# Splitting fp32 projections into fp32r heads and remainders in the front of an attention and expert layer

**Profile.** One profiled execution on the slowest core, in us unless ns is written; L12 is line 12 of the kernel. 1 busy time (PEld: TensorE's weight loads), 2 busy tenths in 40 slices (PEclk: granted clock), 3 DMA queues, 4 the chain that ended last, 5 costly groups with the idle time before them and its releaser, 6 DMA issues.

```text
span 336.3 us, 6109 instructions
## 1 busy us (share of the span) xinstructions
PE 321.4 (96%) x2016; PEld 176.2 (52%) x2017; DVE 250.5 (74%) x311; ACT 216.7 (64%) x359; POOL 147.1 (44%) x144
## 2 busy tenths in 40 slices
PE   6899999979999999999999999999997999999994
PEld 2464465533343333333333332227885888888882
DVE  6456489988999999899999997466973665756123
ACT  1384213266888888888889889996674666675200
POOL 7207974516874040250704004334958653543062
PEclk9999999999999999999999999999999999999999
DMA  7933907349290495400022000845111111111044
GB/s 208 289 120 135 178 10 246 85 158 188 51 251 18 157 423 186 179 3 1 2 92 99 4 1 3 312 174 156 31 49 38 55 47 47 58 43 40 20 114 148
DMA packets 19591, 37.14 MB, mean 110 GB/s; under 512 B 4421, under 2 KB 11973, under 8 KB 18405
## 3 DMA queue, kind: packets, MB, share of 16 engines
q1 hardware_dynamic: 15312, 30.03, 28.3%
q0 software_dynamic: 1264, 4.06, 4.1%
q10 hardware_dynamic: 2992, 2.75, 2.7%
HBM read 26.39 MB, written 10.22 MB: 109 GB/s over the span
## 4 chain that ended last, share of the span: by engine, by line
PE 77%; DVE 8%; issue 6%; POOL 4%; DMA 2%; ACT 1%; ACTq 1%; POOLq 1%; DVEq 0%
PE ps L1242 20%; PE ps L1234 20%; PE ps L1076 7%; PE ps L1350 6%; PE ps L1139 5%; DVE negmax L659 4%; PE ps L1335 4%; PE ps L1337 3%; PE ps L1332 3%; POOL work L1038 2%; PE ps L1344 1%; DMA work<-sorted_y,dest_i 1%; PE ps L1118 1%; PE ps L1302 1%; PE ps L1063 1%
## 5 line engine op out<-in xcount | busy, mean ns | idle before, releaser
L659 DVE TENSOR_REDUCE negmax<-ps 128x1 f32<-128x1024 f32 x128 | 152.8, 1220 | 20.0 <-PE ps L1139 19.6
L1139 PE MATMUL ps<-stacks 48*128 48x512 f32 x256 | 85.4, 445 | 2.3 <-DVE negmax L659 2.2
L1234 PE MATMUL ps<-stacks 50*128 50x512 f32 x256 | 84.8, 449 | 0.4 <-ACT probs L529 0.4
L535 ACT ACTIVATE probs<-ps 128x512 f32<-128x512 f32 x136 | 73.4, 598 | 13.1 <-PE ps L1234 9.7
L1234 PEld LDWEIGHTS ps<-stacks 50*128 50x128 f32 x256 | 35.8, 184 | 57.3 <-ACT probs L535 26.9
L1242 PE MATMUL ps<-probs,v_ones 128*32 128x256 f32 (+1 forms) x568 | 51.8, 436 | 0.0
L1013 POOL TENSOR_TENSOR staged<-arena,staged 128x1024 fp32r<-128x1024 f32 x15 | 36.5, 2436 | 30.5 <-ACT staged L563 30.5
L1139 PEld LDWEIGHTS ps<-stacks 48*128 48x128 f32 x256 | 35.3, 184 | 14.2 <-DVE negmax L659 9.9
L535 ACT ACTIVATE resid<-ps 128x512 f32<-128x512 f32 x68 | 36.9, 599 | 7.5 <-PE ps L1234 6.6
L563 ACT CAST staged<-arena 128x1024 fp32r x30 | 31.2, 1045 | 13.7 <-PE ps L1337 13.6
L1076 PE MATMUL ps<-work 128*128 128x512 f32 x64 | 33.4, 639 | 1.0 <-ACT probs L517 0.9
(11 more groups left out here) (148 smaller groups left out, 412.7 us busy)
## 6 DMA issues: line engine op xcount, KB each, us to landing
arena<-gate_up SPq DMA_DIRECT2D x8, 1024.0 KB, 6.7
arena<-down SPq DMA_DIRECT2D x8, 512.0 KB, 7.9
parts_k<-parts SPq DMA_DIRECT2D x8, 256.0 KB
parts_q<-parts SPq DMA_DIRECT2D x8, 256.0 KB
sorted_x<-den POOLq DMA_DIRECT2D x1, 1920.0 KB, 8.4
tile_x<-sorted_x SPq DMA_DIRECT2D x15, 128.0 KB, 2.0
sorted_y<-probs ACTq DMA_DIRECT2D x15, 128.0 KB, 1.7
stacks<-parts_k SPq DMA_DIRECT2D x6, 256.0 KB, 4.4
```

The lines of the kernel that those rows point to most:

```text
L535: nc.scalar.activation(probs_of[step % 3][:, j, :], ps[:, ring_bank(e), :], ACT.Exp, scale=HD ** -0.5).then_inc(ring_read, 1)
L659: nc.vector.tensor_reduce(negmax[:, c, side, 4 * jj + qt:4 * jj + qt + 1], ps[:, 2 + 2 * (i % 2):4 + 2 * (i % 2), :], AX.XY, ALU.max, nega ...
L1139: last = pe.matmul(ps[:, 2 + 2 * (n % 2) + kh, :], q_stack[rows, g, c, jj, qt * P:(qt + 1) * P], k_stack[rows, g, jj, kh * HALF:(kh + 1) * ...
L1234: pe.matmul(ps[:, ring_bank(e), :], k_stack[rows, g, j % SLOTS, kt * P:(kt + 1) * P], q_stack[rows, g, c, j % SLOTS, :], start=True, stop= ...
```

**Old kernel.**

| what | value |
|---|---|
| time, median of 3 (lowest to highest) | 339.63 us (339.54 to 342.29) |
| profiled execution: time, span | 338.1 us, 336.3 us |
| TensorE busy in the span | 321.4 us (96%) |
| VectorE busy | 250.5 us (74%) |
| ScalarE busy | 216.7 us (64%) |
| GpSimd busy | 147.1 us (44%) |
| granted TensorE clock, every stretch | 1.00 |
| 25 to 46 us: TensorE, VectorE, ScalarE, GpSimd busy | 21.00, 12.94, 6.90, 17.91 us |
| 46 to 60 us: the same | 13.30, 13.79, 3.40, 7.15 us |
| 60 to 70 us: the same | 9.15, 8.76, 4.19, 5.39 us |
| 85 to 205 us (steps): the same | 119.93, 114.28, 104.16, 39.14 us |

**Computes.**

```python
xn = _layernorm(x)                          # x: 1024 tokens x 256
# attention: 16 heads of 16
q_lat, kv_lat = xn @ Wq_down.T + bq_down, xn @ Wkv_down.T + bkv_down
q_half, k_half = q_lat @ Wq_up.T + bq_up, kv_lat @ Wk_up.T + bk_up
q = concatenate([q_half, rotary(q_half)]);  k = concatenate([k_half, rotary(k_half)])
v = kv_lat @ Wv_up.T + bv_up
attn = softmax(q @ k.T / sqrt(16)) @ v
a = attn @ Wo.T + bo
# experts: shared, and the top 1 of 8 (512 wide)
shared = silu(xn @ shared_gate_w) * (xn @ shared_up_w) @ shared_down_w
logits = xn @ router_w.T                    # each token goes to its best expert
xr = xn * sigmoid(top logit)
routed = (up(xr) * silu(gate(xr))) @ down[expert]
out = x + a + shared + routed
```

**Change tried.** The normalised tokens leave PSUM as an fp32r head (ScalarE copies) and an fp32r remainder (VectorE subtracts the head from PSUM). The latent weights (ScalarE and GpSimd) and the shared expert's gate and up weights (VectorE, in two halves) are split likewise, and each of these fp32 products becomes three fp32r products. The router's fp32 products are laid on four strips of 32 columns, and summed over halves of the features by four small products against a doubled identity. Routing stands earlier: logits after 10 maxima, ranks after 14, the tile table within the first 26 instead of after 29. Values are copied out of PSUM by ScalarE without bias; the value bias is multiplied with the output weights late in attention, and added to the output bias. 30 shared products instead of 28 stand before the steps, the last two in step 0. The remainders of q and k for the later heads are stored after the second set of row maxima has been loaded. The split of F over partitions is now chunk by chunk, for the shared down weights too.

```diff
         attn = work[:, 4 * T:6 * T].rearrange("p (r t) -> p r t", r=2)
-        x_t = work[:, 4 * T:6 * T].rearrange("p (k t) -> p k t", k=KH)
         sgu = work[:, 2 * T:4 * T].rearrange("p (k n) -> p k n", k=KH)
+        x_head = [nc.alloc_sbuf_tensor_at(f"x_head{c}", [P, KH, HALF], F32R, offset=(resid_at, den_at + 4 * T)[c]) for c in range(2)]
+        x_low = nc.alloc_sbuf_tensor_at("x_low", [P, KH, T], F32R, offset=work_at + 4 * 4 * T)
+        gate_head = nc.alloc_sbuf_tensor_at("gate_head", [P, KF, KH, P], F32R, offset=resid_at + 4 * T)
+        up_head = nc.alloc_sbuf_tensor_at("up_head", [P, KF, KH, P], F32R, offset=den_at)
+        sgu_head = (gate_head, up_head)
+        sgu_low = nc.alloc_sbuf_tensor_at("sgu_low", [P, KH, GU], F32R, offset=work_at + 4 * 2 * T)
...
-            store_parts(4, 1)
+            sp.wait_ge(vb_turned, 32)
+            for r in range(2):
+                sp.dma_start(v_bias[:, r:r + 1], bias_dram[r].unsqueeze(1)).then_inc(vb_in, 16)
             negmax_load(0, 0, 0)
-            for n in range(5, 8):
+            negmax_load(1, 0, 1)
+            for n in range(4, 8):
                 store_parts(n, 1)
...
-            act.dma_start(v_wt, v_w).then_inc(vw_in, 16)
-            act.dma_start(v_bias, v_b.partition_broadcast(P)).then_inc(vw_in, 16)
...
-            for hf in range(2):
-                act.wait_ge(xt_psum, 2 * hf + 1)
-                nc.scalar.copy(x_t[:, 0, hf * HALF:(hf + 1) * HALF], ps[:, 2 * hf, :]).then_inc(xt_ready_a, 1)
-            act.wait_ge(latw_in, 32)
+            act.wait_ge(latw_in, 16)
+            nc.scalar.copy(lat_parts[:, 0, :, :], lat_wt).then_inc(lat_head_ready, 1)
             for c in range(2):
+                for k in range(KH):
+                    act.wait_ge(xt_psum, 2 * c + k + 1)
+                    nc.scalar.copy(x_head[c][:, k, :], ps[:, 2 * c + k, :]).then_inc(x_head_ready, 1)
...
+            def v_copy(t):
+                act.wait_ge(v_psum, t // 2 * 2 + 2)
+                if t == 0:
+                    act.wait_ge(ones_ready, 2)
+                    act.wait_ge(ones_in, 32)
+                for r in range(2):
+                    nc.scalar.copy(v_ones[:, r::2, t, :, r * HD:(r + 1) * HD],
+                                   ps[:, 7, (t % 2) * H:(t % 2) * H + H].rearrange("p (g r j d) -> p g r j d", r=2, j=GH, d=HD)[:, :, r]).then_inc(v_ready, 1)
...
             act.wait_ge(top_ready, 1)
             nc.scalar.activation(esc[:, :], top, ACT.Exp, scale=-1.0).then_inc(esc_ready, 1)
+            late_up(6)
...
-            for hf in range(2):
-                dve.wait_ge(xt_psum, 2 * hf + 2)
-                nc.vector.tensor_copy(x_t[:, 1, hf * HALF:(hf + 1) * HALF], ps[:, 2 * hf + 1, :]).then_inc(xt_ready_v, 1)
+            for c in range(2):
+                for k in range(KH):
+                    dve.wait_ge(x_head_ready, 2 * c + k + 1)
+                    nc.vector.tensor_tensor(x_low[:, k, c * HALF:(c + 1) * HALF], ps[:, 2 * c + k, :], x_head[c][:, k, :].bitcast(F32),
+                                            ALU.subtract).then_inc(x_low_ready, 1)
...
+            def split_shared(a):
+                for w in range(2):
+                    head = sgu_head[w][:, a:a + 2, :, :]
+                    nc.vector.tensor_copy(head, sgu_rows(sgu, w, a)).then_inc(sgu_heads, 1)
+                    dve.wait_ge(sgu_heads, a + w + 1)
+                    nc.vector.tensor_tensor(sgu_rows(sgu_low, w, a), sgu_rows(sgu, w, a), head.bitcast(F32), ALU.subtract).then_inc(sgu_lows, 1)
+
+            dve.wait_ge(sgu_in, 16)
+            split_shared(0)
...
+                front_pair(n)
+            dve.wait_ge(lg_psum, 4)
+            nc.vector.tensor_copy(lg.rearrange("p (c t) e -> p t c e", c=2), ps[:, 6, 0:NT * E].rearrange("p (t c e) -> p t c e", c=2, e=E)).then_inc(lg_ready, 1)
             dve.wait_ge(lg_ready, 1)
             nc.vector.tensor_reduce(top, lg, AX.X, ALU.max).then_inc(top_ready, 1)
             dve.wait_ge(top_ready, 1)
             route(nc.vector.tensor_tensor(pick, lg, top.unsqueeze(2).to_broadcast([P, NT, E]), ALU.is_equal))
...
+            front_pair(10)
             route(nc.vector.tensor_tensor(pick2, pick, weight_of, ALU.mult))
             route(nc.vector.tensor_reduce(pickmax, pick2, AX.X, ALU.max))
-            for n in range(14, 16):
-                row_max(n, 0, n)
-            v_out(4)
-            v_out(5)
+            route(nc.vector.tensor_tensor(onehot, pick2, pickmax.unsqueeze(2).to_broadcast([P, NT, E]), ALU.is_equal))
+            nc.vector.tensor_copy(onehot_bf, onehot.rearrange("p t e -> p (t e)")).then_inc(onehot_ready, 1)
+            front_pair(12)
+            dve.wait_ge(rank_psum, 1)
+            nc.vector.tensor_copy(ranks.rearrange("p a t e -> p (a t e)"), ps[:, 6, H:H + 2 * NT * E]).then_inc(ranks_ready, 1)
+            front_pair(14)
...
+            front_pair(16)
+            front_pair(18)
+            front_pair(20)
+            dve.wait_ge(rank_step, 1 + NT)
+            route(nc.vector.tensor_tensor(cmp3, passed[:, NT, :].unsqueeze(2).to_broadcast([P, E, E]), steps_128, ALU.is_gt))
+            route(nc.vector.tensor_reduce(tiles_of, cmp3, AX.X, ALU.add))
+            route(nc.vector.tensor_tensor(cmp3, tiles_of.unsqueeze(1).to_broadcast([P, E, E]), earlier, ALU.mult))
+            route(nc.vector.tensor_reduce(start_of, cmp3, AX.X, ALU.add))
+            front_pair(22)
+            route(nc.vector.tensor_tensor(end_of, start_of, tiles_of, ALU.add))
+            route(nc.vector.tensor_tensor(cmpj, end_of.unsqueeze(1).to_broadcast([P, TILES, E]), tile_no, ALU.is_le))
+            route(nc.vector.tensor_reduce(tile_exp, cmpj, AX.X, ALU.add))
+            nc.vector.tensor_scalar(tile_exp_i[:, :], tile_exp, float(E - 1), None, ALU.min).then_inc(start_ready, 1)
+            front_pair(24)
...
-            dve.wait_ge(rank_step, 1 + NT)
-            route(nc.vector.tensor_tensor(cmp3, passed[:, NT, :].unsqueeze(2).to_broadcast([P, E, E]), steps_128, ALU.is_gt))
...
+            dve.wait_ge(bias_psum, 1)
+            dve.wait_ge(out_bias_in, 16)
+            nc.vector.tensor_tensor(out_bias, ps[:, 7, 0:H], out_bias, ALU.add).then_inc(bias_ready, 1)
...
+            pool.wait_ge(lat_head_ready, 1)
+            nc.gpsimd.tensor_tensor(lat_parts[:, 1, :, :], lat_wt, lat_parts[:, 0, :, :].bitcast(F32), ALU.subtract).then_inc(lat_low_ready, 1)
...
             shared_unit(4)
-            low(0)
-            low(1)
-            shared_unit(5)
-            low(2)
-            low(3)
...
+            shared_unit(5)
+            low(0)
+            low(1)
             shared_unit(6)
             shared_unit(7)
+            low(2)
+            low(3)
...
-            pe.wait_ge(latw_in, 32)
+            pe.wait_ge(lat_low_ready, 1)
             for c in range(2):
-                pe.wait_ge(xt_ready_a, c + 1)
-                pe.wait_ge(xt_ready_v, c + 1)
                 for k in range(KH):
-                    last = pe.matmul(ps[:, 4 + c, :], lat_wt[:, k, :], x_t[:, k, c * HALF:(c + 1) * HALF],
-                                     start=(k == 0), stop=(k == KH - 1))
+                    pe.wait_ge(x_head_ready, 2 * c + k + 1)
+                    for part in range(2):
+                        pe.matmul(ps[:, 4 + c, :], lat_parts[:, part, k, :], x_head[c][:, k, :], start=(k == 0 and part == 0), stop=False)
+                for k in range(KH):
+                    pe.wait_ge(x_low_ready, 2 * c + k + 1)
+                    last = pe.matmul(ps[:, 4 + c, :], lat_parts[:, 0, k, :], x_low[:, k, c * HALF:(c + 1) * HALF], start=False, stop=(k == KH - 1))
...
-                if i == 0:
-                    pe.wait_ge(sgu_in, 16)
+                if k == 0 and u in (0, 2):
+                    pe.wait_ge(sgu_lows, u + w + 1)
                 if k == 0 and n >= 2:
                     pe.wait_ge(gu_read, n if n == 2 * NT - 1 else n - 1)
-                last = pe.matmul(ps[:, SHARED_BANKS[n], :], sgu[:, k, w * F + fc:(w + 1) * F:KF], x_t[:, k, c * HALF:(c + 1) * HALF],
-                                 start=(k == 0), stop=(k == KH - 1))
+                bank, head = ps[:, SHARED_BANKS[n], :], sgu_head[w][:, fc, k, :]
+                pe.matmul(bank, head, x_head[c][:, k, :], start=(k == 0), stop=False)
+                pe.matmul(bank, head, x_low[:, k, c * HALF:(c + 1) * HALF], start=False, stop=False)
+                last = pe.matmul(bank, sgu_low[:, k, w * F + fc * P:w * F + (fc + 1) * P], x_head[c][:, k, :], start=False, stop=(k == KH - 1))
                 if k == KH - 1:
                     last.then_inc(gu_psum, 1)
...
-            def router_product(c):
-                pe.wait_ge(turned_ready, 3 + c)
-                for k in range(KH):
-                    last = pe.matmul(ps[0:E, 6 + c, :], router_t[:, k, :], x_t[:, k, c * HALF:(c + 1) * HALF],
-                                     start=(k == 0), stop=(k == KH - 1))
+            def router_products():
+
```

(181 more changed lines are left out.)

54 lines of the change are left out of this document (21 added, 33 removed).

**Predicted.** VectorE was taken to limit the front: 37.8 us of maxima pairs, 6.5 of routing, cutting and turning, 3 of waits make 47.3 instead of 57.7. So 339.6 - 10.4 gave 329.0 us, range 325.5 to 335.0.

**After the run.** The edit cost 9.0% of the run time.

The changed kernel takes 370.63 us (median of four, 369.56 to 372.97), the kernel before 339.59: a ratio of 1.090, 95% interval 1.084 to 1.095. It is 31 us slower. Single executions of either kernel run a stretch at the lower clock and come out some per cent longer; the ratios here leave those out. The profiled execution took 372.97 us, its span is 371.2 us.

A forecast was written before the change was run, and what follows sets the result against it.

The forecast's parts named there:

- What the front saves should reach the end: Steps behind the front (2.45 us each) are left as they were, so the front's saving should shorten the whole kernel.
- The product of the value bias: Late in attention, the bias products were said to cost up to 1 us.
- The sizes of the products: TensorE, front: three fp32r matmuls take about 0.70 us for an fp32 product's 1.02; 32 products save 10 us.
- The router: TensorE, front: two groups of 1.81 us become about 2 us in strips side by side, 1.5 us saved.
- The splits: VectorE, front: 2.8 us of token remainders and about 4.5 us of weight splits, mostly ahead of the maxima in idle time.
- The first maximum: Start of the row maxima on VectorE, at 25.54 us before: should come up to 1 us sooner.
- The front's gain: First to 32nd maximum on VectorE: 47.3 us after the change in place of 57.7, 10.4 us less.
- 3 us for waits: VectorE, first to 32nd maximum: an estimated 3 us of waits for TensorE and ScalarE.
- What it does beside the maxima: VectorE, first to 32nd maximum: some 6.5 us of routing and of cutting and turning the maxima.
- The strongest way to a slower kernel: Front: TensorE's short gaps halve the clock for 20 us of products, giving about 349 us; slower had chance 0.03.

**Why the prediction was wrong.**

The changed kernel is 31 us slower, 370.6 against 339.6, because it makes TensorE wait three times, 3.82, 4.93 and 14.6 us, for transfers that it put late or no longer had slack for; each wait is followed by a stretch in which the clock is granted at half. The fp32r products are not the cause. With the three waits moved out of the way and every product kept, the kernel took 334.1 us, 0.978 of before (0.974 to 0.982); one execution in five took 347.6, by a fall of the clock without a long wait. With none of the new products, but the new order of SyncE's queue, the kernel before took 358.0 us instead of 339.7.

**"What the front saves should reach the end", since the steps behind it are left as they were: this step failed.** The instructions of the steps are nearly the same, but what they wait for is not. The change sends the stores of the later remainders out behind the second load of row maxima. They then run beside GpSimd's scatters of the routed tokens, whose last landing took 7.23 us instead of 1.53. GpSimd cuts the third set of row maxima into heads and remainders only after that landing, VectorE stops 4.52 us for the cut, and TensorE 3.82 us. Before, the cut was done at 106.3 us and used at 107.2: the slack was 1 us. Issuing the stores ahead of that load did not bring the cut back in time. In the run that did so the last scatter landed 6.9 us after its issue, at 101.9 us, only 0.8 us sooner than before, while VectorE, by the front's own gain, came for the cut at 100.4 us, 6.9 us sooner. With GpSimd's wait for the scatters moved behind the cut, 348.9 us became 334.1. The second wait, 4.93 us, is a load of maxima behind 24 loads of stacks (the operands of the score products) in SyncE's queue, which themselves waited for the late stores; with the stores ahead of the second load of maxima, 353.6 us became 348.9. The two share one stretch of half clock, so the sizes depend on the order in which they are taken away; together they are 19.5 us.

**The product of the value bias was put at "up to 1 us": the term was mis-sized by the wait for its weights.** The two matmuls are short, 1.1 us in the run with their weights loaded early, but the output weights had been needed only after attention, and their load stood behind the last experts' in SyncE's queue. TensorE waited 14.6 us for them. With the load moved ahead, 370.6 us became 353.6: 17.0 us. The prediction looked for what the change adds on TensorE and not for when its operand is in.

**The sizes of the products were nearly right.** A product of three fp32r matmuls was put at 0.70 us; it takes 0.69, but 0.89 as the first behind row maxima, so such a pair of products takes 1.59 us and saves 0.45, not 0.64. The router was put at about 2 us and takes 1.85. The splits lie ahead of the maxima, as said. The first maximum was to come up to 1 us sooner; it came 1.0 us sooner with the clock full, and 0.02 in the changed kernel's own profile.

**The front's gain was put at 10.4 us and is about 6.** With the clock full, the stretch from the first maximum to the 32nd shrank from 57.7 to 51.6 us, not to 47.3. The prediction made VectorE its limit and allowed 3 us for waits: this term was mis-sized. VectorE still idled ten times for row maxima, 6.4 us in all, since in TensorE's program these stand behind shared, router or value products. What it does beside the maxima, routing above all, was put at 6.5 us and took 7.4. In the changed kernel's own profile less was left, the 32nd maximum ending 2.3 us sooner than before, because the clock was at half from about 36.9 to 43.7 us and from 77.8 to 81.3.

**The strongest way to a slower kernel was named half right.** It said that the clock may fall to half because TensorE waits in short gaps, and gave 349 us. The clock fell, but mainly behind long waits, and in the steps rather than the front. Around the first wait, 3.82 us without a matmul, it fell to 0.50, and it stood there until about 139 us, past the second. In the profiles of three runs without these two waits it was 1.00 from 110 to 139 us. The Trainium skill, "TensorE: Matmul & The Clock Gate", section "HAM oscillation", describes this: waits for transfers between batches of matmuls bring the clock down to half, and the next batch starts slow. The trace agrees, by its 0.50 behind each of the three waits. But the clock also fell without a long wait, as the forecast feared: in the run with all three waits moved, one execution was at 0.50 from 76 to 110 us and took 347.6 us.

What stays open: why the clock dipped at 36.9 us in one profile, where no wait of TensorE exceeded 1 us in the 7 us before, and at 76 us in another, where none exceeded 0.6 us in the 16 us before, while it held 1.00 in other profiles with the same waits (the kernel before, too, has single executions of 346.5 and 345.7 us at a mean clock of 0.97); and how much of the scatter's late landing is other traffic, since no run took that traffic away alone.

**What to carry to other kernels.**

When a change moves or shortens a stage, go through the in-order queues and ask of each transfer when its consumer will now want it: an operand used earlier needs its load moved earlier too, and a wait that had 1 us of slack on an engine off the path becomes the path once the path gets faster. Price a wait of TensorE by what follows it as well: here one of 4.4 us cost 14.8 us in all, most of it by half clock behind it. Putting back one queue's old order is no clean undo when other engines' orders have changed with it; here it brought a new wait of 3.2 us.

**What the runs showed of the hardware.**

The lower clock outlasted the wait. In the run where only GpSimd's cut was late, TensorE stood 4.4 us and then worked without a gap from 107 us on, and still the granted clock was 0.50 from 110 to 120 us and 0.53 from 120 to 130; it was 1.00 again from 130. From 110 to 120 us 60 matmuls ran; at the full clock behind it there were 736 in 80 us, 92 in ten. A fall without a long wait lasted longer still. In one execution of the run in which that wait was moved as well, the clock was at 0.50 from about 76 to 110 us, with TensorE busy throughout from 76 us on and no wait above 0.6 us in the 16 us before.

Scatters that GpSimd issues landed 1.53 us after the last was issued in the kernel before. Twelve loads of stacks ran beside them there too, but the last of them had been issued by 96.7 us, and the mean busy share of the DMA engines was 0.30 in the microsecond behind the last scatter's issue. In the changed kernel, with stores beside the scatters, it was 0.89 in that microsecond, and the landing took 7.2 us; in four more runs, with stores or more loads beside the scatters, it took 4.9 to 6.9. The Trainium skill, "DMA: Bandwidth & Descriptors", section "SWDGE vs HWDGE vs iDMA", says that the software and hardware queues feed the same DMA engines, which take turns between them. The longer landings fit that, but no run here separates it from other causes.
